# Context normalisation leaves TensorE: a transpose through DRAM and VectorE, K and Q stacked through DRAM, casts moved to ScalarE

## The chip, the cores and the metric

The kernel runs on one core of a Trainium2 chip. The metric is the device time of one launch in microseconds (us). The engines of a core run their own instruction streams and meet only at semaphores: TensorE (PE; PEld is its weight load), VectorE (DVE), ScalarE (ACT), GpSimd (POOL) and SyncE (SP), which here issues every DMA.

## The reference

For each of 16 samples b, two layers are computed, all in float32. x and ctx are 256 x 512 per sample (C = 256 rows, N = 512 columns).

```python
# layer 0, non-local block; theta, phi, g have 128 outputs
theta = theta_w @ x + theta_b;  phi = phi_w @ ctx + phi_b;  g = g_w @ ctx + g_b
W  = theta.T @ phi / 512                     # 512 x 512
y  = (W @ g.T).T
x1 = batchnorm(w_w @ y + w_b) + x            # 256 x 512
# layer 1, 16 heads of 32, tokens are the 256 rows
a  = layernorm(ctx) * gamma + beta           # over the 512 columns
Q = x1 @ Wq.T;  K = a @ Wk.T;  V = a @ Wv.T
P = softmax(Q K^T / sqrt(32) with mask)      # per head, 256 x 256
out = x1 + tanh(gate) * ((P V) @ Wo.T)
```

## The kernel before, in words

Every product of float32 matrices is made of three matmuls on halves: a value is cut into a high part (a cast to the float32r type) and a low part (the value minus its high part), and `product` (line 916) adds high x high, high x low and low x high. So nearly each operand costs a cast, which names end in `H_done`, and a subtraction, `L_done`.

The order of the work is written by hand in `turn(cb, nb, pb)`, once for each engine. One turn attends for sample cb (current), projects K, Q, V of sample nb = cb + 1, and prepares sample pb = cb + 2 (context, its statistics, phi and g, theta, and the normalised context). Turn (none, 0, 1) comes first, then 14 turns with all three samples (cb = 0 to 13), then (14, 15, none) and (15, none, none). There are so 15 turns that prepare a sample, 14 of them beside an attention.

TensorE in a full turn: 16 `scores_t` (head k of cb, lines 1079), with K, Q projections (`k_tile`, `q_tile`), `attend` and the layer 0 products put between them; then the last `q_tile`, 4 matmuls of V and `attend(3)`; then `scores(0)` to `scores(15)` of nb (line 1042), which only serve to find each row's maximum, with the rest of V (`v_matmuls`) and 12 output matmuls (`o_matmuls`) after scores 0 to 9, `phi_g` after scores 11 and 12, `a_transposed` after 13 (line 925: eight 128 x 128 transposes of the normalised context `cin` into PSUM banks D0 and D1), `theta` after 14, and 12 output matmuls at the end. `scores(8)` and `scores(0)` wait for `half_in[1]` and `half_in[0]`: the DMAs that have filled half of `kst` and `qst`.

`kst` and `qst` hold, per head, rows 0 to 31 high, 32 to 63 and 64 to 95 a second copy or the low part, so that one matmul of 97 rows does all three products and the mask. K and Q come out of TensorE with the heads of a group side by side on 128 partitions (`ks`, `qs`; `qs` and the phi and g operand share the tile `gp`), and each head has to be moved to partitions 0 to 31. Before the change `k_move` and `q_move` (ACT, line 541) copy the high part, 4 instructions for a half of K or Q; `low_rows` (SP, line 255) copies the low part by 4 DMAs; `high_again` (SP, line 262) copies the stacked high part to its second place by one DMA of 256 KB. SP issues in its written order and each issue waits for its own semaphores.

`normalise` (ACT, lines 459 and 464) makes the normalised context in place in `cin` with 4 instructions, late in the turn; TensorE transposes it; `a_transposed_out` (ACT, line 480) takes it out of PSUM with gamma and beta into `a32`, and line 486 cuts the high part `aT`. `a32` is also `o32`, the attention's output.

`phi_g_high` (DVE: bias add line 653, cast line 659) empties the banks C0 and C1 that `phi_g` filled; `theta` writes C0 and so waits for `pg32_done`, the first bias add. `maxima_rows` (DVE, lines 816 and 818) cuts the transposed maxima. `attended` (DVE) casts the attention output at line 769.

```python
after(pe, pg32_done, s, 1)                     # theta(s), before its matmuls into C0
after(pe, half_in[n // 8], nb, HALF_IN)        # scores(n), for n of 0 and 8
```

## Time and profile before

| | |
|---|---|
| median of 3 runs | 772.22 us (771.47 to 772.63) |
| the profiled execution | 771.48 us |
| its span, first to last instruction | 769.6 us |
| mean granted TensorE clock | 0.995 of full |
| PE busy | 752.9 us, 98% |
| DVE busy | 587.5 us, 76% |
| ACT busy | 517.6 us, 67% |
| POOL busy | 355.6 us, 46% |
| DMA | 64.73 MB, queue share 30.8% of 16 engines |

The span is what lies between the first and the last instruction; the profiled execution took 1.9 us more. PE's busy time counts matmuls that are pipelined, so a single matmul's duration is longer than the time until the next can start; the chain of work shows what each really adds.

### The profile page before, as it was taken

The numbers are of one execution on the slowest core, as the hardware profiler recorded it, in microseconds if no ns is written. First come the engines' busy times: TensorE is split into PE (matmuls) and PEld (weight loads), VectorE is DVE, ScalarE is ACT, GpSimd is POOL, SyncE is SP. The second block draws the span as 40 slices with busy tenths as digits, with TensorE's granted clock in tenths as the row PEclk, the third lists the DMA queues.
The fourth block names the chain that finished last, engine by engine and source line by source line (L and its number), as shares of the span: only waits on it lengthen the run. The fifth ranks groups of instructions, "written<-read, shape, count | busy, mean of one in ns | idle before, by whom it ended". The sixth has DMA issues, their size and how long they took to land.

```text
span 769.6 us, 17826 instructions
## 1 busy us (share of the span) xinstructions
PE 752.9 (98%) x6024; PEld 642.4 (83%) x6024; DVE 587.5 (76%) x1016; ACT 517.6 (67%) x870; POOL 355.6 (46%) x363
## 2 busy tenths in 40 slices
PE   6988999999999999999999999999999999999998
PEld 6877888888889888888888889888888888889875
DVE  7667777867878687777968778787787968787686
ACT  5576867667585766867667585776758677586733
POOL 4354455445445453455455445553444545445501
PEclk9999999999999999999999999999999999999999
DMA  8341513224141332413224142322513134150221
GB/s 272 93 114 41 127 57 87 54 69 123 56 110 49 94 79 69 123 56 89 49 74 118 56 123 61 85 63 69 123 56 96 43 88 105 63 130 30 58 56 56
DMA packets 33686, 64.73 MB, mean 84 GB/s; under 512 B 7410, under 2 KB 9090, under 8 KB 31618
## 3 DMA queue, kind: packets, MB, share of 16 engines
q1 hardware_dynamic: 33666, 64.46, 30.8%
q8 instruction: 12, 0.20, 0.1%
q14 instruction: 8, 0.07, 0.0%
HBM read 21.90 MB, written 8.40 MB: 39 GB/s over the span
## 4 chain that ended last, share of the span: by engine, by line
PE 91%; DVE 3%; DMA 2%; ACT 1%; SPq 1%; issue 1%; ACTq 0%; DVEq 0%
PE D L916 23%; PE C L916 22%; PE E L916 11%; PE ST L1079 8%; PE PV L1103 8%; PE ST L1042 5%; PE PV L1113 3%; PE D L1042 3%; PE PV L975 2%; PE C L1000 2%; PE D L925 2%; DMA qst<-qst 1%; SPq L255 1%; PE PV L1056 1%; ACT kst L541 1%
## 5 line engine op out<-in xcount | busy, mean ns | idle before, releaser
L420 POOL TENSOR_TENSOR pts<-pt 128x256 f32<-128x256 f32 x240 | 174.9, 742 | 216.8 <-ACT pt L515 142.6
L515 ACT ACTIVATE pt<-ST 128x512 f32<-128x512 f32 x248 | 138.9, 587 | 106.4 <-PE ST L1079 106.4
L753 DVE RECIPROCAL rec<-PV 128x256 f32<-128x256 f32 x62 | 109.0, 1758 | 26.1 <-PE PV L1113 22.2
L809 DVE TENSOR_REDUCE nmx<-ST 128x2 f32<-128x512 f32 x160 | 106.7, 683 | 11.6 <-PE ST L1042 10.4
L916 PE MATMUL C<-wv,cs 128*128 128x512 f32 x384 | 109.3, 396 | 0.0
L916 PE MATMUL D<-cs,wk 128*128 128x256 f32 x768 | 101.1, 281 | 0.0
L916 PE MATMUL D<-xs,wq 128*128 128x256 f32 x768 | 100.7, 281 | 0.0
L916 PE MATMUL E<-wo,os_ 128*128 128x512 f32 x360 | 99.7, 399 | 0.1
L1079 PE MATMUL ST<-qst,kst 99*128 99x256 f32 x496 | 96.5, 292 | 0.0
L916 PEld LDWEIGHTS D<-cs,wk 128*128 128x128 f32 x768 | 95.0, 188 | 0.2
L916 PEld LDWEIGHTS D<-xs,wq 128*128 128x128 f32 x768 | 94.9, 188 | 0.0
L1079 PEld LDWEIGHTS ST<-qst,kst 99*128 99x128 f32 x496 | 75.2, 190 | 16.2 <-ACT pt L515 7.0
L541 ACT ACTIVATE qst<-gp 32x512 fp32r<-32x512 f32 x128 | 80.7, 630 | 4.1
L541 ACT ACTIVATE kst<-ks 32x512 fp32r<-32x512 f32 x128 | 80.4, 628 | 2.7
L809 DVE TENSOR_REDUCE nmx<-D 128x2 f32<-128x512 f32 x96 | 63.2, 688 | 13.0 <-PE D L1042 13.0
L916 PEld LDWEIGHTS E<-wo,os_ 128*128 128x128 f32 x360 | 62.4, 189 | 9.8 <-DVE res L829 0.4
L916 PEld LDWEIGHTS C<-wv,cs 128*128 128x128 f32 x384 | 64.4, 189 | 6.3
L1042 PE MATMUL ST<-kst,qst 97*128 97x256 f32 x320 | 67.0, 293 | 0.2
L1103 PE MATMUL PV<-pt,vt 128*32 128x256 f32 x992 | 66.4, 385 | 0.0
L399 POOL TENSOR_TENSOR os_<-a,os_ 128x512 fp32r<-128x512 f32 x30 | 38.9, 1297 | 57.1 <-DVE os_ L769 57.1
L1042 PEld LDWEIGHTS ST<-kst,qst 97*128 97x128 f32 x320 | 56.0, 191 | 9.8 <-DVE nmx L809 1.1
L736 DVE TENSOR_TENSOR ks<-D,ks 128x512 fp32r<-128x512 f32 x32 | 22.1, 692 | 50.1 <-ACT ks L526 50.1
(123 smaller groups left out, 1219.2 us busy)
## 6 DMA issues: line engine op xcount, KB each, us to landing
cin<-ctx SPq DMA_DIRECT2D x16, 512.0 KB, 3.7
xin<-x SPq DMA_DIRECT2D x16, 512.0 KB, 4.5
kst<-ks SPq DMA_DIRECT2D x128, 64.0 KB
kst<-kst SPq DMA_DIRECT2D x32, 256.0 KB
qst<-gp SPq DMA_DIRECT2D x128, 64.0 KB
qst<-qst SPq DMA_DIRECT2D x32, 256.0 KB
out<-res SPq DMA_DIRECT2D x15, 512.0 KB, 3.0
pt<-wkT SPq DMA_DIRECT2D x1, 1024.0 KB, 8.0
```

Source lines behind the costliest of these rows:

```text
L399: pool.tensor_tensor(os_[:, 1, 2 * i:2 * i + 2, :], o32[:, 2 * i:2 * i + 2, :], os_[:, 0, 2 * i:2 * i + 2, :].bitcast(F32), ALU.subtract). ...
L420: pool.tensor_tensor(pts[:, k % 4, :], pt[:, k % 8, 0:C], pt[:, k % 8, C:2 * C], ALU.add).then_inc(pts_done[0], 1)
L515: act.activation(pt[:, k % 8, :], TB[k % len(TB)][:, :], ACT.Exp, scale=SCALE).then_inc(exp_done[0], 1)
L541: act.activation(dst[0:DH, n:n + 2, :], src[DH * j:DH * j + DH, 0, 2 * half:2 * half + 2, :].bitcast(F32), ACT.Copy).then_inc(moved[half][ ...
L736: dve.tensor_tensor(dst, bank_[:, :].rearrange("p (a t) -> p a t", a=2), hi.bitcast(F32), ALU.subtract).then_inc(done[0], 1)
L753: dve.reciprocal(rec[:, :], src[:, C:2 * C]).then_inc(rec_done[0], 1)
L809: dve.tensor_reduce(nmx[:, :, n], SB[n][:, :].rearrange("p (a s) -> p a s", a=2), AX.X, ALU.max, negate=True).then_inc(max_done[0], 1)
L916: last = pe.matmul(dst, left(a, k), right(b, k), start=(n == 0), stop=(n == len(jobs) - 1))
L1042: last = pe.matmul(SB[n][:, t * C:(t + 1) * C], qst[0:R_MASK + 1, n, t * P:(t + 1) * P], kst[0:R_MASK + 1, n, :], start=True, stop=True)
L1079: last = pe.matmul(TB[k % len(TB)][:, s * C:(s + 1) * C], kst[0:R_ALL, n, s * P:(s + 1) * P], qst[0:R_ALL, n, :], start=True, stop=True)
L1103: pe.matmul(dst[DH * j:DH * j + DH, 0:C], vt[:, s, DH * h:DH * h + DH], pt[:, (g % 2) * 4 + j, s * C:(s + 1) * C], start=(s == 0), stop=(s ...
L1113: last = pe.matmul(dst[DH * j:DH * j + DH, C:2 * C], ones[:, :], pts[:, j, :], start=True, stop=True)
```

## The change

1. TensorE's eight transposes of the normalised context in each turn are removed. ACT's `normalise_apart` writes the normalised context to `xhat` (in the tile `pg32`) instead, earlier in the turn (after `q_high(1)`) and with its 32-column blocks reordered; `store_xhat` writes it to DRAM (`xb`, 512 KB), `shuffle` reads it back by 4 DMAs in pieces of 512 bytes into `a32`, and `transposed` (DVE, after `maximum(10)`) transposes 32 x 32 blocks into `cin`. `a_transposed_out` then reads `cin`. Sample 0 keeps TensorE's way.
2. K and Q are stacked through DRAM: for each half, `store_part` writes the high and the low part (256 KB each) to `kb` or `qb`, and `load_rows` reads three copies of 256 KB to partitions 0 to 31, 32 to 63 and 64 to 95. ACT's 16 moves a turn, the 16 low copies and the 4 second copies of SP go.
3. Casts go from DVE to ACT: those of phi and g (`phi_g_cast`), of the attention output (`o_high`) and of the maxima (`m_high`), and ACT cuts `aT`'s high part later.
4. SP's order changes: both halves of K are stored first, `load_x` comes earlier, and `store_xhat` stands ahead of `stack_q(nb, 1)`; `load_c` waits for `a32_done` in place of the transposes. POOL's `make_rstd` stands ahead of `out_low(1)`.
5. `scores` uses four PSUM banks in turn for all 16 heads, as the transposes no longer need D0 and D1.

```diff
--- before.py
+++ after.py
@@ -138,6 +138,10 @@
         o32 = a32
+        xhat = pg32[:, :, :].rearrange("p (k a) c -> p k (a c)", k=KC)
+        xhatT = cin[:, :, :].rearrange("p k n -> p (k n)").rearrange("p (d c) -> p d c", d=KN)
+        xb = nc.dram_tensor("xb", (C, N), F32, kind="Internal").ap()
+        kb, qb = (nc.dram_tensor(n, (2, 2, P, 2 * C), F32, kind="Internal").ap() for n in ("kb", "qb"))
@@ -152,7 +156,7 @@
-        SB = [(DB + ST)[n % 4] if n < 10 else ST[n % 2] for n in range(H)]
+        SB = [(DB + ST)[n % 4] for n in range(H)]
@@ -178,11 +182,13 @@
-        HALF_IN = (2 * 5 + 1) * 16
+        xb_stored, shuffled, xT_done = sem("xb_stored", 16), sem("shuffled", 64), sem("xT_done", 1)
+
+        HALF_IN = (2 * 3 + 1) * 16
...
         half_in = [sem(f"half{i}_in", HALF_IN) for i in range(2)]
-        k_moved = [sem(f"k_moved{i}", 4) for i in range(2)]
-        q_moved = [sem(f"q_moved{i}", 4) for i in range(2)]
+        kH_out, kL_out = [sem(f"kH_out{i}", 16) for i in range(2)], [sem(f"kL_out{i}", 16) for i in range(2)]
+        qH_out, qL_out = [sem(f"qH_out{i}", 16) for i in range(2)], [sem(f"qL_out{i}", 16) for i in range(2)]
@@ -238,7 +244,7 @@
-                after_plain(sp, aT_full, s, 0)
+                after_plain(sp, a32_done, s, 0)
@@ -247,20 +253,25 @@
-            def low_rows(s, half, dst, low, row, done):
-
+            def store_part(s, half, part, src, dst, done, out_):
+
+                after_plain(sp, half_in[half], s, 0)
                 after_plain(sp, done, s, half + 1)
-                d = dst[:, :, :].rearrange("p (f j g) t -> p f j g t", f=2, j=4)
-                for j in range(4):
-                    sp.dma_start(d[row:row + DH, half, j, :, :].bitcast(F32),
-                                 low[DH * j:DH * j + DH, 2 * half:2 * half + 2, :].bitcast(F32)
-                                 ).then_inc(half_in[half][0], 16)
-
-            def high_again(s, half, dst, row, moved):
-
-                after_plain(sp, moved[half], s, 4)
-                sp.dma_start(dst[row:row + DH, 8 * half:8 * half + 8, :].bitcast(F32),
-                             dst[0:DH, 8 * half:8 * half + 8, :].bitcast(F32)).then_inc(half_in[half][0], 16)
+                sp.dma_start(dst[half, part],
+                             src[:, part, 2 * half:2 * half + 2, :].rearrange("p g c -> p (g c)").bitcast(F32)
+                             ).then_inc(out_[half][0], 16)
+
+            def load_rows(half, dst, row, src, part):
+                sp.dma_start(dst[row:row + DH, 8 * half:8 * half + 8, :].rearrange("p (j g) c -> p j (g c)", j=4).bitcast(F32),
+                             src[half, part].rearrange("(j d) c -> d j c", d=DH)).then_inc(half_in[half][0], 16)
+
+            def store_k(s, half):
+                store_part(s, half, 0, ks, kb, KH_done, kH_out)
+                store_part(s, half, 1, ks, kb, KL_done, kL_out)
+
+            def store_q(s, half):
+                store_part(s, half, 0, qs, qb, QH_done, qH_out)
+                store_part(s, half, 1, qs, qb, QL_done, qL_out)
@@ -269,11 +280,34 @@
                              ).then_inc(half_in[half][0], 16)
-                low_rows(s, half, kst, ks[:, 1, :, :], 2 * DH, KL_done)
+                after_plain(sp, kH_out[half], s, 16)
+                load_rows(half, kst, 0, kb, 0)
+                load_rows(half, kst, DH, kb, 0)
+                after_plain(sp, kL_out[half], s, 16)
+                load_rows(half, kst, 2 * DH, kb, 1)
             def stack_q(s, half):
-                low_rows(s, half, qst, qs[:, 1, :, :], DH, QL_done)
-                high_again(s, half, qst, 2 * DH, q_moved)
+                after_plain(sp, qH_out[half], s, 16)
+                load_rows(half, qst, 0, qb, 0)
+                load_rows(half, qst, 2 * DH, qb, 0)
+                after_plain(sp, qL_out[half], s, 16)
+                load_rows(half, qst, DH, qb, 1)
+
+            def store_xhat(s):
+
+                after_plain(sp, xhat_done, s, 2)
+                after_plain(sp, shuffled, s, -64)
+                sp.dma_start(xb.rearrange("(k p) n -> p k n", p=P), xhat).then_inc(xb_stored[0], 16)
+
+            def shuffle(s, cb):
+                after_plain(sp, xb_stored, s, 0)
+                after_plain(sp, aL_done, s, 0)
+                if cb is not None:
+                    after_plain(sp, oL_done, cb, 2)
+                for r in range(4):
+                    sp.dma_start(a32[DH * r:DH * r + DH, :, :].rearrange("j d (b i) -> j (d b i)", i=DH)
+                                 .rearrange("j (b n) -> j b n", n=P),
+                                 xb.rearrange("(b j) (r n) -> r j b n", j=DH, r=4)[r]).then_inc(shuffled[0], 16)
@@ -309,20 +343,28 @@
                 if nb is not None:
-                    stack_k(nb, 0)
+                    store_k(nb, 0)
+                    if cb is None:
+                        stack_k(nb, 0)
+                    store_k(nb, 1)
+                    if pb is not None and cb is not None:
+                        load_x(pb)
...
                         stack_k(nb, 1)
-                    high_again(nb, 0, kst, DH, k_moved)
-                    if pb is not None and cb is not None:
-                        load_x(pb)
+                    else:
+                        stack_k(nb, 0)
+                    store_q(nb, 0)
...
                         stack_k(nb, 1)
-                    high_again(nb, 1, kst, DH, k_moved)
+                    store_q(nb, 1)
+                    if pb is not None:
+                        store_xhat(pb)
...
-
+                    if pb is not None:
+                        shuffle(pb, cb)
@@ -421,9 +463,12 @@
                             out_low(0)
+                    if pb is not None:
+                        make_rstd(pb)
...
                 if pb is not None:
-                    make_rstd(pb)
+                    if cb is None:
+                        make_rstd(pb)
@@ -464,6 +509,27 @@
+            def normalise_apart(s):
+
+                after(act, nmean_done, s, 1)
+                after(act, pgL_done, s, 0)
+                for k in range(KC):
+                    act.activation(xhat[:, k, :].rearrange("p (r d i) -> p r d i", r=4, d=KN),
+                                   cin[:, k, :].rearrange("p (d r i) -> p r d i", r=4, d=KN),
+                                   ACT.Identity, bias=nmean[:, k:k + 1]
+                                   ).then_inc(centred[0], 1)
+                after(act, rstd_done, s, 1)
+                for k in range(KC):
+                    after(act, centred, s, k + 1)
+                    act.activation(xhat[:, k, :], xhat[:, k, :], ACT.Identity, scale=rstd[:, k:k + 1]
+                                   ).then_inc(xhat_done[0], 1)
+
+            def phi_g_cast(s, i):
+                after(act, pg32_done, s, i + 1)
+                act.activation(gpv[:, 2 * i:2 * i + 2, :, 0, :],
+                               pg32[:, 2 * i:2 * i + 2, :].rearrange("p m (w c) -> p m w c", w=2), ACT.Copy
+                               ).then_inc(pgH_done[0], 1)
@@ -475,16 +541,23 @@
                 for d in range(KN):
-                    if d % 2 == 0:
+                    if is_first(s):
                         after(act, aT_full, s, d // 2 + 1)
-                    act.activation(a32[:, d, :], DB[d // 2][:, (d % 2) * C:(d % 2) * C + C], ACT.Identity,
+                        normal = DB[d // 2][:, (d % 2) * C:(d % 2) * C + C]
+                    else:
+                        after(act, xT_done, s, 0)
+                        normal = xhatT[:, d, :]
+                    act.activation(a32[:, d, :], normal, ACT.Identity,
...
                                    scale=vec[:, V_LG + d:V_LG + d + 1]).then_inc(a32_done[0], 1)
-                    if d % 2:
-                        after(act, a32_done, s, d + 1)
-                        after(act, pg_full, s, 2)
-                        act.activation(aT[:, 0, d - 1:d + 1, :], a32[:, d - 1:d + 1, :], ACT.Copy
-                                       ).then_inc(aH_done[0], 1)
+                    if is_first(s) and d % 2:
+                        a_high(s, d // 2)
+
+            def a_high(s, i):
+                after(act, a32_done, s, 2 * i + 2)
+                after(act, pg_full, s, 2)
+                act.activation(aT[:, 0, 2 * i:2 * i + 2, :], a32[:, 2 * i:2 * i + 2, :], ACT.Copy
+                               ).then_inc(aH_done[0], 1)
@@ -533,22 +606,22 @@
-                def move(dst, src, half, j, done, moved):
-
-                    after(act, ST_full, nb, 8 * half - 8)
-                    after(act, done, nb, half + 1)
-                    n = 8 * half + 2 * j
-                    act.activation(dst[0:DH, n:n + 2, :], src[DH * j:DH * j + DH, 0, 2 * half:2 * half + 2, :].bitcast(F32),
-                                   ACT.Copy).then_inc(moved[half][0], 1)
-
-                k_move = lambda half, j: move(kst, ks, half, j, KH_done, k_moved)
-                q_move = lambda half, j: move(qst, qs, half, j, QH_done, q_moved)
...
+
+                def o_high(i):
+                    after(act, O_full, cb, 0)
+                    after(act, o32_done, cb, 2 * i + 2)
+                    act.activation(os_[:, 0, 2 * i:2 * i + 2, :], o32[:, 2 * i:2 * i + 2, :], ACT.Copy
+                                   ).then_inc(oH_done[0], 1)
+
+                def m_high(half):
+                    after(act, mT_full, nb, half + 1)
+                    after(act, mrow_in, nb, 32 * half)
+                    act.activation(mrow[:, 0, :], PV[0:H // 2, 0:C], ACT.Copy).then_inc(mH_done[0], 1)
@@ -574,25 +647,20 @@
                     exp(k)
-                    if projects:
-                        k_move(0, k - 8)
+                if attends and projects:
+                    o_high(0)
...
                     q_high(0)
-                    q_move(0, 0)
-                    q_move(0, 1)
                 exp(12)
-                if projects:
-                    q_move(0, 2)
-                    q_move(0, 3)
...
                     q_high(1)
-                    for j in range(4):
-                        k_move(1, j)
-                    for j in range(4):
-                        q_move(1, j)
+                if pb is not None:
+                    normalise_apart(pb)
+                if attends and projects:
+                    o_high(1)
@@ -605,9 +673,17 @@
                     x_high(pb)
-                    normalise(pb)
+                if projects:
+                    m_high(0)
+                if pb is not None:
                     a_transposed_out(pb, cb)
+                    for i in range(2):
+                        phi_g_cast(pb, i)
+                    for i in range(2):
+                        a_high(pb, i)
                     theta_high(pb)
+                if projects:
+                    m_high(1)
@@ -648,7 +724,17 @@
+            def transposed(s):
+
+                after(dve, cH_done, s, 1)
+                after(dve, cL_done, s, 1)
+                after(dve, shuffled, s, 0)
+                dve.transpose(xhatT, a32[:, :, :].rearrange("p d (b i) -> p (d b i)", i=DH)
+                              .rearrange("p (b d i) -> p d b i", d=KN, i=DH)).then_inc(xT_done[0], 1)
             def phi_g_out(s, i):
+                if not is_first(s):
+                    after(dve, xb_stored, s, 0)
@@ -664,7 +750,6 @@
                 phi_g_out(s, i)
-                phi_g_cast(s, i)
@@ -762,11 +847,6 @@
                                               ALU.subtract).then_inc(last_oL_done[0], 1)
-                    elif g % 2:
-                        i = g // 2
-                        after(dve, O_full, cb, 0)
-                        after(dve, o32_done, cb, g + 1)
-                        dve.tensor_copy(os_[:, 0, g - 1:g + 1, :], o32[:, g - 1:g + 1, :]).then_inc(oH_done[0], 1)
@@ -813,7 +893,6 @@
                     after(dve, mrow_in, nb, 32 * half)
-                    dve.tensor_copy(mrow[:, 0, :], PV[0:H // 2, 0:C]).then_inc(mH_done[0], 1)
@@ -872,6 +951,9 @@
                     maximum(10)
+                if pb is not None:
+                    transposed(pb)
+                if projects:
@@ -916,11 +998,9 @@
-            def a_transposed(s_, nb):
+            def a_transposed(s_):
...
                 for d in range(KN):
-                    if d % 2 == 0 and nb is not None:
-                        after(pe, max_done, nb, 9 + d // 2)
@@ -955,7 +1035,7 @@
             phi_g(0, 1, None)
-            a_transposed(0, None)
+            a_transposed(0)
@@ -1035,7 +1115,7 @@
                     elif n >= 4:
-                        after(pe, max_done, nb, n - 3 if n < 12 else n - 1)
+                        after(pe, max_done, nb, n - 3)
@@ -1216,8 +1296,6 @@
                         phi_g(pb, n - 11, nb)
-                    if pb is not None and n == 13:
-                        a_transposed(pb, nb)
...
                 if pb is not None and attends:
```

## Rows read from the trace of the kernel before

**Rows 1.** The page: busy us of each engine (share) xinstructions, and the chain's shares.
```profile
PE 752.9 (98%) x6024; PEld 642.4 (83%) x6024; DVE 587.5 (76%) x1016; ACT 517.6 (67%) x870; POOL 355.6 (46%) x363
...
PE 91%; DVE 3%; DMA 2%; ACT 1%; SPq 1%; issue 1%; ACTq 0%; DVEq 0%
```

**Rows 2.** The chain of work in one full turn: start us, us, what.
```profile
378.76 0.88 PE D L925 x8
...
379.88 1.39 PE C L916 x6
```

**Rows 3.** Timeline of PE: scores(8) of three turns, then theta.
```profile
50.66 0.74 PE L1042 MATMUL D<-kst,qst 97*128 97x256 f32 x4 [1.91 <-DMA qst<-qst]
...
143.33 0.50 PE L1042 MATMUL D<-kst,qst 97*128 97x256 f32 x2 [0.44 <-DMA qst<-qst]
...
372.72 0.40 PE L1042 MATMUL D<-kst,qst 97*128 97x256 f32 x2
...
379.71 1.55 PE L916 MATMUL C<-xs,thw 128*128 128x512 f32 x6
```

**Rows 4.** Timeline of SP's issues, second half of one full turn.
```profile
362.47 0.71 SPq L269 DMA_DIRECT2D kst<-mask_bias  x1
363.30 2.44 SPq L255 DMA_DIRECT2D kst<-ks  x4
...
369.29 0.55 SPq L262 DMA_DIRECT2D qst<-qst  x1
...
386.75 0.39 SPq L242 DMA_DIRECT2D cin<-ctx  x1
```

**Rows 5.** Stretches: us, five engines' busy us (count), granted clock, DMA share, GB/s.
```profile
367.25:371.75 4.50, 4.50 (x24) 3.82 (x24) 4.44 (x8) 2.33 (x5) 1.95 (x2) 1.00 0.79 175
...
386.50:388.00 1.50, 1.50 (x15) 1.50 (x14) 0.84 (x3) 0.35 (x1) 0.50 (x1) 1.00 0.92 339
388.25:390.50 2.25, 2.25 (x27) 1.95 (x29) 1.06 (x3) 1.33 (x4) 1.44 (x2) 1.00 0.64 233
```

**Rows 6.** DMA issues by line: KB each, median us from issue to landing.
```profile
cin<-ctx SPq DMA_DIRECT2D x16, 512.0 KB, 3.7
...
out<-res SPq DMA_DIRECT2D x15, 512.0 KB, 3.0
...
out<-res SPq DMA_DIRECT2D x2, 256.0 KB, 2.0
```

**Rows 7.** Timeline of ACT and DVE, same turn: the last Q tile's halves.
```profile
362.85 0.59 ACT L526 ACTIVATE gp<-D 128x512 fp32r<-128x512 f32 x1
...
363.48 0.69 DVE L736 TENSOR_TENSOR gp<-D,gp 128x512 fp32r<-128x512 f32 x1 [0.94 <-ACT gp L526]
```

**Rows 8.** Groups of instructions by shape: busy us, mean ns | idle before.
```profile
L753 DVE RECIPROCAL rec<-PV 128x256 f32<-128x256 f32 x62 | 109.0, 1758 | 26.1 <-PE PV L1113 22.2 <-issue 3.4 <-PE PV L1108 0.5
...
L541 ACT ACTIVATE kst<-ks 32x512 fp32r<-32x512 f32 x128 | 80.4, 628 | 2.7
...
L459 ACT ACTIVATE cin<-cin,nmean 128x512 f32<-128x512 f32 x32 | 21.4, 716 | 15.9 <-issue 15.9
...
L659 DVE CAST gp<-pg 128x512 fp32r<-128x512 f32 x32 | 15.4, 480 | 1.0
...
L689 DVE TENSOR_TENSOR cs<-cin,cs 128x1024 fp32r<-128x1024 f32 x1 | 1.2, 1220 | 0.0
```

**Rows 9.** Timeline of DVE from maximum(10) to the first bias add, same turn.
```profile
375.44 0.68 DVE L809 TENSOR_REDUCE nmx<-ST 128x2 f32<-128x512 f32 x1
376.04 0.40 DVE L816 CAST mrow<-PV 8x256 fp32r<-8x256 f32 x1
376.47 0.41 DVE L818 TENSOR_TENSOR mrow<-PV,mrow 8x256 fp32r<-8x256 f32 x1
376.81 1.27 DVE L809 TENSOR_REDUCE nmx<-ST 128x2 f32<-128x512 f32 x2
378.01 0.67 DVE L653 TENSOR_TENSOR pg<-C,bias_pg 128x512 f32<-128x512 f32 x1
```

## The prediction

> **What bounds the kernel now.** I read the page's busy times first: PE is busy 98% of the span [rows 1], so time is saved only by giving PE fewer instructions or by ending a wait of PE, and lost by every new wait of PE. The chain of work comes second: 91% of it lies on PE [rows 1], and in a full turn all of it, so what a PE instruction is worth is what it adds there: the eight transposes add 0.88 us [rows 2], though each has a longer duration by itself. Third, I looked for what PE waits for when it does wait: in a few turns scores(8) waits 0.44 us for the DMA that fills `qst`, and in the first turn 1.91 us [rows 3]. So the second half of the stacking is already just in time, before anything is added to it. Fourth, the timelines of SP, ACT and DVE around that place and around theta give the slack of the new steps. The granted clock is at its full level in these stretches [rows 5], and nothing in the change makes PE idle long, so I leave it there.
>
> The sum is made against the profiled execution, 771.5 us (span 769.6 and 1.9 around it), which is 0.7 us under the median of the runs, 772.2.
>
> **Removed from PE.** 15 turns lose eight transposes: 15 x 0.88 = 13.2 us less, if nothing else moves.
>
> **The wait of theta.** This is the first place where it is given back. theta writes C0 and needs the first bias add of DVE (line 653), and DVE has a new instruction before it. In the shown turn maximum(10) begins at 375.44 and, as the next instruction follows 0.60 later, hands over at 376.04; the cast and the subtraction of the maxima take until 376.81, maxima 11 and 12 until 378.01, the bias add until 378.68 [rows 9]. theta starts at 379.71 on the timeline of PE [rows 3] (379.88 in the chain's count [rows 2]), so DVE has about 1.0 us to spare. In the new order the cast goes (0.43 us from start to start) and the block transpose of 1024 columns comes. The trace has no such transpose. The nearest row is DVE's subtraction of 128 x 1024 from SBUF, 1.22 us; below it stand two casts of 512 columns, 0.96 us; above it the dear operation, the reciprocal, at 1.76 us for 256 columns, four of which would be 7.0 us [rows 8]. I take 1.22, as the operation moves each element once as the subtraction does, and treat the far end as a rival. DVE is then later by 1.22 - 0.43 = 0.79, PE is earlier by 0.88, together 1.67 against 1.0 of slack: theta waits 0.6 to 0.7. I take 0.62: 15 x 0.62 = 9.3 us. At 0.96 the wait is 0.36, 5.4 us in all.
>
> The subtraction of the maxima now waits for ACT's cast, but ACT has no other work there once its moves and the late `normalise` are gone. PE's theta is the only one that sees DVE's delay: scores(14) needs only maximum(10).
>
> **The stacking of the second half.** This is the term that decides. Bytes first: a half of K or Q costs 256 KB of low parts and 256 KB of second copy before; after, 512 KB of stores and 768 KB of loads. Between the last Q tile and scores(8) the queue must now carry the K loads (768 KB), the Q stores (512 KB), the store of the normalised context (512 KB, since SP has it ahead of `stack_q(nb, 1)`), and the Q loads (768 KB), some of which wait for others to land. Step by step in the shown turn:
>
> K's half can't start earlier than before: its mask row waits for the last scores_t and is issued at 362.47, the next DMA at 363.30 [rows 4]. I count three K loads at 0.55 us an issue, as the similar copy at 369.29 [rows 4], until 365.0. The first bytes move about 1.5 us after an issue (the context load issued at 386.75 moves bytes in the stretch from 388.25 [rows 4, 5]), so from 364.8. The price of 256 KB: from DRAM to 128 partitions the context load moved 524 KB in 2.25 x 0.64 = 1.44 us of all 16 engines, 0.72 for 256 KB; the stack copies of before, SBUF to 32 partitions, moved 787 KB in 4.50 x 0.79 = 3.56 us, 1.19 for 256 KB [rows 5]. A load from DRAM to 32 partitions has one side of each, and I take the middle, 0.95. Three loads: 364.8 + 2.85 = 367.65. A store to DRAM moved 509 KB in 1.50 x 0.92 = 1.38 us, 0.69 for 256 KB [rows 5]. The Q stores can be issued from 365.0, as ACT and DVE have the halves at 363.44 and 364.17 [rows 7], and move behind the loads: 368.35 and 369.05. The context store's source is ready at 363.44 + 4 x 0.71 = 366.3 [rows 7, 8], so SP issues it ahead of the Q loads without much waiting, and its 1.4 us end at 370.45. A Q load may be issued when the high store has landed; a store of 256 KB lands 2.0 us after its issue [rows 6], 0.9 of it before the bytes and 0.6 after them less the 0.69 between, so I count 0.6 after the last byte: 368.95, and three issues end at 370.6. Their bytes start when the queue is free, 370.45, and end at 373.3. The context load lands in the stretch in which its bytes end (386.75 + 3.7 = 390.45 [rows 4 to 6]), which I count as 0.1 us after the last byte; the stack copies need up to about 1.1 (bytes end by 371.75 [rows 5], scores(8) is at 372.72 and waits in some turns [rows 3]); I take 0.6: 373.9. scores(8) would start at 372.72 [rows 3]. PE waits 1.2 us.
>
> With the cheap ends throughout (0.72 a load, 0.1 to land) the last byte is at 371.95 and the landing at 372.05: no wait. With the dear ones (1.19, 1.1) they are 374.74 and 375.85: 3.1 us. In 14 full turns: 14 x 1.2 = 16.8 us, bounds 0 and 43. What stands behind the waiting matmul on PE is everything, so a wait is paid in full; the Q halves are set by ACT and DVE, which are not delayed by it within the turn. The last stacking turn has no context store and loses nothing.
>
> The Trainium skill (SBUF — State Buffer, "Door 1: The DMA port swizzle") says that 32 adjacent partitions reach only 8 of 16 DMA ports. That speaks against this change, as by it loads to 32 partitions from DRAM would go at the pace of the stack copies of before, whose 221 GB/s of engine time agree; the wait would be the 3.1 us above and the total some 809 us.
>
> **The first half.** Q's first halves reach SP at about 357.6 and 358.3. Store, landing 2.0 later, three issues, first byte 1.5 after the first issue, 2.85 of bytes: about 364.1, landing at 364.2 to 365.2 for scores(0) at 364.6. A lateness here is not added, as it moves scores(8) to the same side of the wait above.
>
> **The first turn.** scores(8) waits 1.91 us behind ACT's sixteen moves [rows 3]; they go (0.63 each [rows 8]), the stores and loads can start some 2 us sooner, so I book a gain of 1.9.
>
> **Moves of casts and ACT.** ACT loses 16 x 0.63 = 10.1 us a turn [rows 8] and gains six casts of 0.4 to 0.65, about 3.3; it is off the path either way. DVE loses some 2.6 us of casts a turn, but only the one before theta's bias add lies on PE's path. phi's and g's casts now run after `a_transposed_out` on ACT and GpSimd's low parts end near 382.7, against 384.6 when the next turn's first product needs them: 1.9 us of cover; if the shuffle or the DVE transpose is late by more than that, PE waits there too. `shuffle` (512 KB in small pieces, issued by 373) lands at about 376 to 377 where DVE comes to its transpose at 376.0 plus PE's wait; covered. Four PSUM banks for scores 10 to 15: PE's waits for maxima there are small already; nothing.
>
> **Sum.** 771.5 - 13.2 + 9.3 + 16.8 - 1.9 = 782.5; I say 783 us.
>
> **Rivals.**
> (a) Faster: the DMA queue keeps up. If the Q loads have landed by 372.7, which needs loads of at most 0.75 us each or stores and loads that overlap in the queue, the 16.8 fall away: 771.5 - 13.2 + 9.3 - 1.9 = 765.7, and with a cheap DVE transpose 762; were theta's wait hidden as well, 756.4. For it: the engines moved 360 GB/s with 128 partitions. Against it: not one stage of the chain has slack, and scores(8) waits in some turns as it is. Chance 0.35. It decides at an average wait under 0.3 us a turn.
> (b) About no change: a wait at scores(8) of 0.3 to 0.5 us, 770 to 773 us. Chance 0.08.
> (c) The 32-partition loads cost 1.19 us each, or the DVE transpose costs twice its row: 14 x 3.1 in place of 14 x 1.2, 809 us; the transpose alone at 2.44 adds 15 x 1.22 = 18, 801. (At the reciprocal's pace, 7.0 us, it would be 15 x 5.8 = 87 us more; I give that 0.02 of the 0.12, as every other DVE row of 512 columns takes 0.5 to 0.75 us, and leave it out of the range.) For it: the only row with 32 partitions. Chance 0.12 for anything over 800.
> (d) My forecast, PE waits at scores(8) by 0.5 to 2.5 us: 773 to 800. Chance 0.45.
>
> **How the numbers follow.** Changes under 0.2% (1.5 us) can't be told from none in a measurement of this kernel. Slower is (d) and (c), 0.57; the same is (b), 0.08; faster is (a), 0.35. Cases of both signs hold much, so the range goes from (a) with the theta wait partly hidden, 758, to (c) at the price of the 32-partition row, 808; the forecast's own range is 773 to 800.
>
> **What would show it.** In the changed kernel: no line 925 after the first sample; a wait of PE (or its weight load) for a DMA into `qst` at scores(8) in nearly every full turn, 1.2 us each, and little before scores(0); a wait of theta (C bank, operands `xs` and `thw`) for DVE's bias add of about 0.6 us; the block transpose at 1.2 us; the DMA queue without a gap from about 365 to 373 of that turn's clock, and 256 KB loads to 32 partitions at about 0.95 us. It is wrong if scores(8) does not wait (then rival (a)), if loads to 32 partitions run as fast as to 128, or if the context store does not hold up the Q loads behind it.

## The result: 8.7% slower, far beyond the forecast

| | before | changed |
|---|---|---|
| median of 4 runs | 772.42 us (771.47 to 773.76) | 838.75 us (834.70 to 845.27) |
| ratio | | 1.0865 (95%: 1.0788 to 1.0943) |
| profiled execution, span | 771.48, 769.6 us | 845.27, 843.5 us |
| mean granted TensorE clock | 0.995 | 0.966 |
| DMA: moved, share of 16 engines | 64.73 MB, 30.8% | 130.79 MB, 56.8% |
| PE busy | 98% | 91% |

The direction was forecast; the time, 838.75 us, lies outside the range of 758 to 808. The profiled execution happens to be the slowest of the four.

The page of the changed kernel, parts 3 and 4 (queue: packets, MB, share of 16 engines; then the chain's shares), against [rows 1]:

```profile
q1 hardware_dynamic: 84786, 130.53, 56.8%
...
PE 58%; DMA 25%; DVE 8%; SPq 6%; issue 3%; ACT 1%; DVEq 0%; ACTq 0%
PE D L998 16%; DMA qb<-gp 13%; PE C L998 12%; DMA qst<-qb 9%; PE E L998 9%; PE ST L1159 6%; SPq L265 4%; PE PV L1183 4%; DVE nmx L889 3%; PE D L1122 3%; PE ST L1122 2%; PE PV L1055 2%; DMA kst<-kb 2%; DVE cin L732 2%; PE PV L1193 2%
```

The chain was 91% PE; now a quarter of it is two transfers, Q's stores and Q's loads. The issues with their landing times (KB each, median us from issue to landing) say which part of that is waiting in the queue:

```profile
kb<-ks SPq DMA_DIRECT2D x64, 256.0 KB, 2.0
qb<-gp SPq DMA_DIRECT2D x64, 256.0 KB, 4.8
```

The same store of 256 KB lands after 2.0 us for K, which finds the queue empty, and after 4.8 for Q, which stands behind loads of K (both medians). The forecast gave Q's first-half store 2.0. The waits of PE (us in total, times, longest):

```profile
PE D L1122 <- DMA qst<-qb: 50.9, 26, 3.1
...
PE C L998 <- DVE pg L739: 4.8, 12, 0.4
```

L1122 is the scores' line, 1042 before. In the 14 full turns PE idles 45.2 us in 23 such waits, 3.2 us a turn. The larger part stands at scores(0), which waits in every one of these turns, 1.5 to 2.8 us and 31.3 us in all; scores(8) waits in nine of them, 0.3 to 2.4 us and 13.9 us in all, 1.0 a turn on the mean. In the kernel before, only one of the 14 has such a wait, the 0.44 us in [rows 3]. Here is a full turn on PE, with both waits and theta's:

```profile
404.70 0.50 PE L1122 MATMUL D<-kst,qst 97*128 97x256 f32 x2 [1.78 <-DMA qst<-qb]
...
414.47 0.50 PE L1122 MATMUL D<-kst,qst 97*128 97x256 f32 x2 [1.49 <-DMA qst<-qb]
...
421.31 1.67 PE L998 MATMUL C<-xs,thw 128*128 128x512 f32 x6 [0.40 <-DVE pg L739]
...
426.56 1.12 PE L1055 MATMUL PV<-gp 128*128 128x256 f32 x8
```

SP's issues in that turn, to be held against [rows 4], and the stretches of the DMA queue (length, five engines' busy us, clock, DMA share, GB/s):

```profile
390.86 0.39 SPq L254 DMA_DIRECT2D xin<-x  x1
391.54 0.70 SPq L280 DMA_DIRECT2D kst<-mask_bias  x1
392.37 1.31 SPq L265 DMA_DIRECT2D kst<-kb  x3
395.92 1.06 SPq L260 DMA_DIRECT2D qb<-gp  x2
399.16 1.27 SPq L265 DMA_DIRECT2D qst<-qb  x3
400.71 0.67 SPq L280 DMA_DIRECT2D kst<-mask_bias  x1
401.47 1.33 SPq L265 DMA_DIRECT2D kst<-kb  x3
402.98 0.84 SPq L260 DMA_DIRECT2D qb<-gp  x2
404.24 0.37 SPq L300 DMA_DIRECT2D xb<-pg  x1
408.85 1.27 SPq L265 DMA_DIRECT2D qst<-qb  x3
```

```profile
400.00:416.00 16.00, 12.73 (x83) 9.77 (x82) 9.87 (x15) 7.24 (x11) 6.82 (x7) 1.00 1.04 246
402.00:407.00 5.00, 3.22 (x33) 2.29 (x23) 3.97 (x5) 2.75 (x5) 1.72 (x3) 1.00 1.06 216
391.00:399.00 8.00, 8.00 (x85) 6.70 (x78) 5.75 (x14) 4.14 (x9) 4.54 (x6) 1.00 0.91 264
```

From 400 to 416 the 16 engines are busy without a pause. The high store of the second half is issued at 402.98 and the load that waits for it at 408.85, 5.9 us later; scores(8) starts at 414.47, another 5.6 us later. The first half has the same picture from 391 to 399: the load of x and K's three loads are ahead of Q's stores. The halves also follow each other without a gap: Q's first-half loads are issued from 399.16 and scores(0) sees them landed at 404.70, while K's second-half loads, issued from 401.47, stand behind them in the one queue.

The price of the change by turns, from the starts of the first product of phi and g (`PV<-gp`): a full turn takes 643.3/14 = 45.95 us before and 704.7/14 = 50.3 after, 61.4 us in all. The first turn adds 5.3 (53.5 against 48.2), the end 2.6, and 4.5 come before the first product (it starts at 18.9 against 14.3). The first turn and the stretch before it have to be taken together, 9.9 us. In this execution VectorE's last low part of gp took 5.04 us beside GpSimd's 4.5 us subtraction of wk, and PE waited 5.2 us for it; in the execution of before it took 0.69, GpSimd's subtraction ran a little later beside VectorE's `x`, two instructions that took 4.8 us, and PE waited 3.4 us for those inside the first turn. In the other kernels below the first product starts at 14.2 to 14.5 us, as before.

### The profile page after: what moved, and what is told of

Read it like the earlier page. It is cut to its first block, busy times and chain, and to the rows that moved or that the text cites. A ratio compares the mean times of both kernels' runs of the same rounds, so it can differ in the third digit from the quotient of the medians.

```text
span 843.5 us, 17530 instructions
## 1 busy us (share of the span) xinstructions
PE 765.3 (91%) x5904; PEld 644.9 (76%) x5904; DVE 581.9 (69%) x939; ACT 411.7 (49%) x706; POOL 352.4 (42%) x363
## 2 busy tenths in 40 slices
DMA packets 84806, 130.79 MB, mean 155 GB/s; under 512 B 8610, under 2 KB 25650, under 8 KB 84786
## 3 DMA queue, kind: packets, MB, share of 16 engines
q1 hardware_dynamic: 84786, 130.53, 56.8%
## 4 chain that ended last, share of the span: by engine, by line
PE 58%; DMA 25%; DVE 8%; SPq 6%; issue 3%; ACT 1%; DVEq 0%; ACTq 0%
PE D L998 16%; DMA qb<-gp 13%; PE C L998 12%; DMA qst<-qb 9%; PE E L998 9%; PE ST L1159 6%; SPq L265 4%; PE PV L1183 4%; DVE nmx L889 3%; PE D L1122 3%; PE ST L1122 2%; PE PV L1055 2%; DMA kst<-kb 2%; DVE cin L732 2%; PE PV L1193 2%
## 5 line engine op out<-in xcount | busy, mean ns | idle before, releaser
L889 DVE TENSOR_REDUCE nmx<-D 128x2 f32<-128x512 f32 x128 | 87.6, 688 | 61.7 <-PE D L1122 61.1
L998 PE MATMUL C<-wv,cs 128*128 128x512 f32 x384 | 118.6, 423 | 0.0
L889 DVE TENSOR_REDUCE nmx<-ST 128x2 f32<-128x512 f32 x128 | 87.5, 686 | 37.0 <-PE ST L1122 36.7
L1122 PE MATMUL D<-kst,qst 97*128 97x256 f32 x256 | 57.6, 311 | 58.7 <-DMA qst<-qb 50.9
L1122 PEld LDWEIGHTS D<-kst,qst 97*128 97x128 f32 x256 | 46.6, 203 | 78.5 <-DMA qst<-qb 47.8
L998 PE MATMUL E<-wo,os_ 128*128 128x512 f32 x360 | 102.7, 408 | 0.2 <-DVE res L908 0.2
L412 POOL TENSOR_TENSOR cs<-cin,cs 128x1024 fp32r<-128x1024 f32 x15 | 35.6, 2375 | 98.1 <-ACT cs L496 98.1
L998 PEld LDWEIGHTS C<-wv,cs 128*128 128x128 f32 x384 | 70.5, 207 | 7.2
L426 POOL TENSOR_TENSOR gp<-pg,gp 128x512 fp32r<-128x512 f32 x30 | 38.3, 1295 | 67.3 <-ACT gp L529 67.3
L1122 PEld LDWEIGHTS ST<-kst,qst 97*128 97x128 f32 x256 | 50.9, 211 | 10.5
```

The costliest lines, as they stand in the source:

```text
L412: pool.tensor_tensor(cs[:, 1, :], cin[:, :, :].rearrange("p k n -> p (k n)"), cs[:, 0, :].bitcast(F32), ALU.subtract).then_inc(cL_done[0], 1)
L426: pool.tensor_tensor(gpv[:, 2 * i:2 * i + 2, :, 1, :], src, gpv[:, 2 * i:2 * i + 2, :, 0, :].bitcast(F32), ALU.subtract).then_inc(pgL_done ...
L889: dve.tensor_reduce(nmx[:, :, n], SB[n][:, :].rearrange("p (a s) -> p a s", a=2), AX.X, ALU.max, negate=True).then_inc(max_done[0], 1)
L998: last = pe.matmul(dst, left(a, k), right(b, k), start=(n == 0), stop=(n == len(jobs) - 1))
L1122: last = pe.matmul(SB[n][:, t * C:(t + 1) * C], qst[0:R_MASK + 1, n, t * P:(t + 1) * P], kst[0:R_MASK + 1, n, :], start=True, stop=True)
```

## The experiments

Medians are of several runs, and ratios are against the kernel before on the same chip.

| kernel | median us | ratio to before (95%) |
|---|---|---|
| stacking through DRAM alone | 825.92 | 1.0705 (1.0685 to 1.0726) |
| context's way and casts, old stacking | 821.28 | 1.0651 (1.0628 to 1.0674) |
| changed, context store behind Q's loads | 872.40 | 1.1297 (1.1267 to 1.1327) |
| changed, x load back | 856.68 | 1.1096 (1.1060 to 1.1132) |
| changed, no second copies | 775.95 | 1.0063 (1.0039 to 1.0086) |
| changed, kept warm | 829.49 | 1.0737 (1.0709 to 1.0765) |
| casts on ScalarE alone | 801.91 | 1.0386 (1.0360 to 1.0413) |
| split stacking | 770.63 | 0.9988 (0.9974 to 1.0002) |
| split stacking, VectorE's end shortened | 760.79 | 0.9856 (0.9831 to 0.9882) |

### The stacking alone

```diff
 # the kernel before, and of the change only: kb, qb, store_part, load_rows, SP's order of them; no moves on ACT
-                    if projects:
-                        k_move(0, k - 8)
...
+                    store_q(nb, 1)
+                    stack_q(nb, 1)
```

> The kernel before with K and Q stacked through DRAM alone; context transposed on TensorE and casts as before. Theory Q (the DMA queue is full of the stacking's own bytes, and PE waits at scores(0) and scores(8) for it): slower, about 800 us (790 to 815), with a PE wait of about 2 us before scores(0) in nearly every turn; the wait before scores(8) is smaller than in the changed kernel, as the 512 KB store of the context is not ahead of the Q loads. Theory X (the context's way through DRAM, its store ahead of the Q loads, the shuffle and theta's wait, costs most): 770 to 780 us.

825.92 us, slower even than theory Q said, and the stacking alone gives 54 of the changed kernel's 66 us. The waits of PE:

```profile
PE D L1038 <- DMA qst<-qb: 41.4, 29, 2.8
```

Twelve of the 14 full turns wait twice, about 1.5 us at scores(0) and 1.2 at scores(8), 2.6 us a turn. So scores(8) waits without any context store in the queue: that store, on which the forecast dwelt, is not the main load.

### The context's way and the casts with the old stacking

```diff
 # the changed kernel with k_move, q_move, low_rows and high_again in place of kb and qb
+                    stack_q(nb, 1)
+                    if pb is not None:
+                        store_xhat(pb)
+                        shuffle(pb, cb)
```

> The changed kernel with the stacking of before put back (moves on ScalarE, low copies, second copies), the context store and shuffle behind the last Q issue. Theory Q: faster than before, 762 to 768 us (13 us of transposes gone, some 6 to 9 given back by theta's wait of about 0.4 us a turn), few PE waits for DMA. Theory X: 800 us or more.

821.28 us: theory Q's number for this one was wrong, and theory X's was met. The waits for `qst` have gone from the full turns, as theory Q said, but PE now waits 2.4 us or more for theta in every one. The timelines of ACT, SP and DVE in a full turn show why:

```profile
387.04 2.59 ACT L595 ACTIVATE kst<-ks 32x512 fp32r<-32x512 f32 x4
389.66 2.60 ACT L595 ACTIVATE qst<-gp 32x512 fp32r<-32x512 f32 x4
```

```profile
394.96 0.37 SPq L287 DMA_DIRECT2D xb<-pg  x1
397.85 1.81 SPq L295 DMA_DIRECT2D a<-xb  x4
```

```profile
402.27 1.25 DVE L735 STREAM_TRANSPOSE cin<-a 128x1024 f32<-128x1024 f32 x1 [2.19 <-DMA a<-xb]
...
404.93 0.67 DVE L742 TENSOR_TENSOR pg<-C,bias_pg 128x512 f32<-128x512 f32 x1
```

```profile
405.66 1.66 PE L1001 MATMUL C<-xs,thw 128*128 128x512 f32 x6 [2.46 <-DVE pg L742]
```

ACT's eight moves of the second half, 5.2 us, are back ahead of the normalisation, so the normalised context is stored late, 6.4 us after scores(0) starts at 388.53, and from that store to the last piece of the shuffle it is 7.3 us; DVE stands before its transpose, and the bias add, and theta with it, stand behind. So each half of the change costs some 50 us alone, and together they cost 66. PE's waits for the stacking don't hide the context's lateness: in the kernel without second copies (below), where no full turn waits for `qst`, the store is issued 1.4 us after scores(0) starts (416.10, 414.71) and DVE finds the context there:

```profile
426.38 1.24 DVE L731 STREAM_TRANSPOSE cin<-a 128x1024 f32<-128x1024 f32 x1
```

What the context's way needs from the other half of the change is an ACT without the moves.

### The casts alone

```diff
 # the kernel before
+                if projects:
+                    m_high(0)
+                if pb is not None:
+                    for i in range(2):
+                        phi_g_cast(pb, i)
                     a_transposed_out(pb, cb)
                     theta_high(pb)
+                if projects:
+                    m_high(1)
```

> The kernel before with the casts of phi and g, of the attention output and of the maxima on ScalarE, nothing else changed. Prediction's view (no cast is on the path): 770 to 775 us. Rival: ScalarE still has its moves here and hands the attention output over later, so that TensorE waits: 780 us or more.

801.91 us, the rival. ACT still has its moves here and hands the casts over late. The waits of PE in this kernel, against none of these in steady turns before:

```profile
PE PV L995 <- DVE mrow L838: 13.7, 15, 2.3
PE ST L1062 <- DVE nmx L830: 5.0, 14, 0.4
PE PV L1123 <- DVE a L782: 3.7, 14, 0.3
```

The cast of the last maxima stands at the end of ACT's queue, and the next turn's first product waits 0.8 us for what comes of it. The forecast had booked casts at nothing "either way"; that holds for the changed kernel, where ACT's moves are gone, and not by itself.

### The context store behind Q's loads

```diff
+                    stack_q(nb, 1)
                     if pb is not None:
                         store_xhat(pb)
-                    stack_q(nb, 1)
```

> The changed kernel with one line moved: the context store is issued behind the Q loads of the second half. Theory Q in its narrow form (the context store is what makes scores(8) wait): the wait at scores(8), 1.3 to 1.8 us, goes, that at scores(0) stays at about 2 us, and the total falls to about 815 us unless the later shuffle holds VectorE's transpose. Rival: the shuffle lands some 3 us later, VectorE waits in front of its transpose, and the time is 835 to 860 us.

872.40 us; the rival's side, and beyond its range. PE's waits:

```profile
PE D L1122 <- DMA qst<-qb: 42.8, 24, 3.0
PE C L998 <- DVE pg L739: 37.1, 15, 3.0
```

The waits for `qst` fall by 8 us in all, 0.5 a turn, where the forecast had the store take 1.4 us of the queue, and theta waits 2.5 us in its turn, though PE still waits 2.7 us a turn for `qst`. So the store ahead of Q's loads costs little and is needed there.

### The load of x behind the first Q half

```diff
-                    if pb is not None and cb is not None:
-                        load_x(pb)
...
                     stack_q(nb, 0)
-                    if cb is None:
+                    if pb is not None:
                         load_x(pb)
```

> The changed kernel with the load of x (512 KB) issued behind the Q loads of the first half, as before the change, instead of ahead of the K loads of that half. Theory Q2 (the wait at scores(0) comes from the x load and three K loads that stand ahead of the Q stores in the queue): the wait at scores(0), 1.8 to 2.7 us, shrinks by about 1.4 us, that at scores(8) grows as the load now stands ahead of the second half; the total changes by less than 10 us either way. Rival: scores(0) waits by the chain of store, landing and three loads alone, and its wait stays.

856.68 us. The wait at scores(0) shrank, in the later turns to 0.5 to 0.9 us, and that at scores(8) grew to about 3 us. Bytes are moved from one wait to the other, and the sum grows from 3.2 to 3.9 us a turn; the total grew by 18 us, more than the 10 that was expected, part of it by the clock (0.958 on the mean). With the same bytes in a full queue, their order moved the waits and also changed their sum.

### Without the second copies

```diff
                 after_plain(sp, kH_out[half], s, 16)
                 load_rows(half, kst, 0, kb, 0)
-                load_rows(half, kst, DH, kb, 0)
...
                 load_rows(half, qst, 0, qb, 0)
-                load_rows(half, qst, 2 * DH, qb, 0)
```

> The changed kernel without the second copy of the high parts (one of three loads of each half of K and Q; the rows keep ones that are written at the start, so the scores lack two of their three products). Theory Q (bytes in the queue at 1.25 us for each 256 KB to 32 partitions set both waits): the wait at scores(0) falls by 1.2 to 2.4 us to nearly nothing, that at scores(8) too, and the total to 775 to 790 us. Rival L (the round trip's fixed latencies set the waits): the waits fall by no more than an issue's 0.5 us each, and the total stays over 820 us.

775.95 us, inside theory Q's range. This kernel leaves out two of the scores' three products, so it is a measurement and not a version to use. A third of the loads gone takes 63 of 66 us back; rival L, fixed latencies, would have left it over 820. PE's waits in this kernel:

```profile
PE C L997 <- DVE pg L738: 5.7, 14, 0.5
...
PE D L1121 <- DMA qst<-qb: 3.6, 1, 3.6
```

The waits for `qst` on PE are in the first turn alone. Two starts of `PV<-gp`, 45.91 us apart (45.79 on the mean of 14), against 45.95 before:

```profile
389.09 1.12 PE L1054 MATMUL PV<-gp 128*128 128x256 f32 x8
...
435.00 1.12 PE L1054 MATMUL PV<-gp 128*128 128x256 f32 x8
```

This also measures the rest of the change: with the queue out of the way, a turn gains 0.16 us where the forecast's terms said 0.88 - 0.62 = 0.26.

### Kept warm

```diff
+                    if n % 8 == 0:
+                        for _ in range(12):
+                            pe.transpose(SB[n][:, 0:P], ident[:, :], ident[:, :])
+                        after(pe, half_in[n // 8], nb, HALF_IN)
                     for t in range(2):
```

> The changed kernel with 12 idle transposes of the identity on TensorE ahead of its wait for the DMAs at scores(0) and at scores(8). Theory C (after a long wait the granted clock falls to half, and that adds to the waits): the mean granted clock rises from 0.97 to over 0.99 and the time falls by 10 to 20 us to 820 to 830. Rival: the clock is a side show; the time stays within 3 us or rises by the transposes' own time.

829.49 us, mean clock 0.994, within the 820 to 830 that was expected. The medians differ by 9 us, the 14 full turns of the two profiled executions by 11.5 (704.7 and 693.1). That is less than the clock costs in the changed kernel, as the twelve transposes take some 1.5 us in front of both waits of each turn, also where PE would have waited less or not at all. The full cost is in the changed kernel's own rows. In its 14 full turns there are ten stretches at a clock of 0.50, nine of 3.4 us and one of 6.8, that begin during or just behind ten of the 23 waits; at half speed they lose 18.7 us. The waits that ran into one were 1.7 to 2.8 us long, but not each of that length did: the wait of 2.26 us at scores(0) that ended at 204.38 did, and the one of the same length that ended at 355.61 did not. Here are a stretch behind a wait of 2.6 us and the one behind 355.61 (columns as above, the clock third from the right), and PE in the first, where four matmuls of 512 columns take 1.84 us in place of 1.09:

```profile
154.00:156.00 2.00, 2.00 (x8) 1.63 (x7) 0.73 (x2) 0.00 (x0) 0.51 (x1) 0.50 1.04 246
...
355.50:359.50 4.00, 3.89 (x21) 3.35 (x22) 2.73 (x5) 1.23 (x2) 1.30 (x1) 1.00 1.04 279
```

```profile
152.80 0.51 PE L1122 MATMUL D<-kst,qst 97*128 97x256 f32 x2 [2.60 <-DMA qst<-qb]
...
153.85 1.84 PE L998 MATMUL C<-wv,cs 128*128 128x512 f32 x4
```

### Two lists of prices

```diff
             sp.wait_ge(stored[0], 16 * (B - 1 + KC))
+            series(0, [(kb[i], pt[:, i, :]) for i in range(4)])                      # stores
+            series(1, [(pt[:, i, :], kb[i]) for i in range(4)])                      # to 128 partitions
+            series(2, [(pr(DH * (i % 2), i // 2), src(i)) for i in range(4)])        # 0-31, 32-63
+            series(3, [(pr(2 * DH * (i % 2), i // 2), src(i)) for i in range(4)])    # 0-31, 64-95
+            series(4, [(pr(DH * (i % 2) + 2 * DH, i // 2), src(i)) for i in range(4)])
```

> The kernel before with seven series of 256 KB transfers appended after its last output, each series waited for before the next: 4 stores to DRAM from 128 partitions; 4 loads to 128 partitions; 4 loads to partitions 0 to 63 (32 at a time); 4 loads to partitions 0 to 31 and 64 to 95 in turn; 4 loads to partitions 64 to 127 (32 at a time); 2 copies SBUF to SBUF from 0-31 to 32-63; 2 copies from 0-31 to 64-95. If the number of partitions sets the price: stores and loads to 128 partitions about 0.7 us for each 256 KB, loads to 32 partitions 1.2 us or more, whichever 32. If only which half of the partitions is in use counts: the series alternating between 0-31 and 64-95 moves nearly as fast as the one to 128. If partitions don't matter and the changed kernel's 1.25 us came from loads and stores mixed: all loads 0.7 us.

> The kernel before with series of 256 KB transfers appended after its last output: 4 stores; 4 loads to 128 partitions; 4 loads to partitions 0 to 63, two pieces of 2 KB in each; 4 pairs of 128 KB loads, to partitions 0 to 31 and 64 to 95; 4 loads to 32 partitions from 8 KB that are contiguous in DRAM. If the count of partitions sets the rate, 0 to 63 moves nearly as fast as 128 (0.7 to 0.8 us for 256 KB). If only the adjacent 64 partitions share their ports, as the Trainium skill's page on SBUF has it, 0 to 63 is as slow as 0 to 31 (1.2 us). Contiguous 8 KB in DRAM: 1.2 us if the SBUF side sets the price, 0.7 to 0.9 if the gather of 2 KB pieces does.

Each series moves 1.05 MB in four transfers of 256 KB (the pairs: eight of 128 KB). The stretches of the first list, each around a whole series, in the order of the diff:

```profile
768.75:772.00 3.25, 0.00 (x0) 0.00 (x0) 0.00 (x0) 0.00 (x0) 0.00 (x0) 0.50 0.85 323
773.00:777.00 4.00, 0.00 (x0) 0.00 (x0) 0.00 (x0) 0.00 (x0) 0.00 (x0) 0.50 0.80 262
778.00:783.50 5.50, 0.00 (x0) 0.00 (x0) 0.00 (x0) 0.00 (x0) 0.00 (x0) 0.50 0.89 191
785.00:790.00 5.00, 0.00 (x0) 0.00 (x0) 0.00 (x0) 0.00 (x0) 0.00 (x0) 0.50 0.90 210
791.50:796.75 5.25, 0.00 (x0) 0.00 (x0) 0.00 (x0) 0.00 (x0) 0.00 (x0) 0.50 0.94 200
```

and of the second: partitions 0 to 63; pairs of 128 KB to 0-31 and 64-95; 32 partitions with 8 KB contiguous in DRAM:

```profile
781.00:786.50 5.50, 0.00 (x0) 0.00 (x0) 0.00 (x0) 0.00 (x0) 0.00 (x0) 0.50 0.91 191
788.00:792.75 4.75, 0.00 (x0) 0.00 (x0) 0.00 (x0) 0.00 (x0) 0.00 (x0) 0.50 0.75 220
794.00:799.25 5.25, 0.00 (x0) 0.00 (x0) 0.00 (x0) 0.00 (x0) 0.00 (x0) 0.50 0.92 200
```

Length times share, over four, is the price of 256 KB in time of all 16 engines, the forecast's own measure. A store costs 0.69 us and a load to 128 partitions 0.80. A load to 32 partitions costs 1.22 us at 0-31 and 32-63, 1.23 at 64-127, and 1.21 with its source contiguous in DRAM; the two last series of the first list, copies from SBUF to SBUF, come to 1.24. Sixty-four adjacent partitions are no better, 1.25. One DMA after the other to 0-31 and 64-95 takes 1.12 at 256 KB each, 8% less; in pairs of 128 KB it takes 0.89 of the engines' time, though the four then last 1.1 us each, as the engines stand idle in between. In the middle of the series to 32 partitions the share reads full at some 200 GB/s: it does not tell that the engines are held up. In the changed kernel the stretch from 402 to 407, mostly loads to 32 partitions, moves 216 GB/s, 262/216 = 1.21 us for 256 KB (262 thousand bytes). So the price is about 1.2 us, the one of the SBUF-to-SBUF row that the forecast had.

### Two versions from what was learned

The split version puts only K through DRAM (in the turn shown above its last store is issued some 13 us before scores(0)), stacks Q as before, and lets DVE transpose behind the first bias add:

```diff
 # the changed kernel; stack_q, q_move as before the change; m_high back on DVE
-                if pb is not None:
-                    transposed(pb)
...
                     phi_g_high(pb, 0)
+                    transposed(pb)
```

> A version that may beat both: K stacked through DRAM (it is ready 13 us ahead of its use), Q stacked as before the change, the context's transpose through DRAM, but VectorE's block transpose behind the first bias add of phi and g, and the casts of the maxima back on VectorE. Theory Q: half of the stacking's new bytes, none of them on Q's late path, so few PE waits at scores(0) and scores(8); theta no longer waits. 13 us of transposes gone, some given back where the context comes late: 760 to 775 us. Rival: the context's round trip (store, shuffle, transpose) ends so late behind ScalarE's Q moves that VectorE waits in front of its transpose and TensorE behind it, as in the kernel with the old stacking: 790 us or more.

770.63 us, in the range of theory Q; the ratio's interval holds 1. No wait for `qst` in any full turn, but a turn still takes 45.8 us. PE's waits:

```profile
PE PV L1147 <- DVE nmx L902: 5.1, 16, 1.3
...
PE E L1009 <- DVE ms L874: 2.6, 14, 0.2
```

They are 0.2 us each in a turn and sit on DVE's long end of it. The last version shortens it:

```diff
 # the split version; the first maxima cast on ACT, theta_low a few instructions later
+                if projects:
+                    m_high(0)
...
-                    theta_low(pb)
+                    if cb is not None and not is_first(cb):   # next turn, behind ms
+                        theta_low(nb)
```

> The split version with VectorE's end of the turn shortened: the first cast of the maxima on ScalarE, and theta's low part behind the next turn's first small products instead of ahead of them. If VectorE's chain is what gave the transposes' 0.88 us back in the split version (TensorE waits 0.22 us for the last maximum and starts the wwT product some 0.5 us late for ms in each turn), a turn falls from 45.8 to 45.1 or 45.3 us and the total to 760 to 766 us. Rival: another wait (ScalarE's aT for the first K tile, or theta's low part for w_y) takes it, and the time stays at 770 us.

760.79 us, 0.9856 (0.9831 to 0.9882): 1.4% below the kernel before, with the interval clear of 1. Two starts of `PV<-gp`, 45.12 us apart where before has 45.85:

```profile
379.64 1.12 PE L1077 MATMUL PV<-gp 128*128 128x256 f32 x8
...
424.76 1.12 PE L1077 MATMUL PV<-gp 128*128 128x256 f32 x8
```

So a turn without the transposes can be 0.73 us shorter, against the 0.88 that they took, once neither the queue nor DVE takes it back.

## Why the prediction was wrong, point by point

- **Removed from PE, 0.88 us a turn.** Held: PE has 120 matmuls fewer, 15 x 8, the last version's turns are 0.73 shorter, and the kernel without second copies fits the difference of this term and the next.
- **DVE's block transpose, 1.22 us.** Measured 1.235 (15 times), from a row of another operation of the same width, so the size was a fortunate analogy. theta waits 0.40 us of PE idleness in most turns, where 0.62 was booked; with the gap in which the matmul before it ends, the no-second-copy turn (0.16 gained of 0.88) puts the whole of DVE's take at 0.72.
- **The second half's queue: this step failed, first by the price of a load.** Its mechanism, K's loads, Q's stores, the context store and Q's loads behind each other on one full queue, is what the timelines show. The price was wrong: "a load from DRAM to 32 partitions has one side of each, and I take the middle, 0.95". It is about 1.2 us, the price of the SBUF-to-SBUF row. The steps' own sum with 1.2: K's loads end at 364.8 + 3.6 = 368.4, the two stores and the context store at 371.2, Q's loads at 374.8, landing 375.4, a lateness of 2.7 us at scores(8) in place of 1.2. (The three parts that the forecast gave a store's 2.0 us, 0.9, 0.69 and 0.6, add up to 2.2; the queue, free at 370.45, set the start of Q's loads there, so nothing followed from it.) Measured, both waits of a turn together are 3.2.
- **The first half: this step failed too.** It was to bring "little before scores(0)", and that is where 31 of the 45 us stand. It is late by the same price and by the load of x and K's loads in front of Q's stores, for which the forecast gave the stores 2.0 us to land where they take 4.8 in the median. "A lateness here is not added" left out that the second half's loads stand behind the late first-half ones. In the turn shown, PE was ready for scores(0) at 402.92, which puts the forecast's first byte of K's second half at about 403.1; Q's first-half loads landed at 404.70, so with 0.6 us from last byte to landing K's bytes could start at 404.1, 1.0 us later. That is an estimate from the order of the issues. A wait at scores(0) in turn gives scores(8) time, so that scores(8) alone waits 1.0 us a turn, near the forecast's 1.2 by luck: the lateness that the forecast missed and the wait ahead of it that it missed nearly cancel there.
- **The clock, left out.** "Nothing in the change makes PE idle long" was false: the stretches at half clock lose 18.7 us in the 14 full turns, and none lies in these turns of the kernel before. The kept-warm kernel gets 9 to 12 us back.
- **The first turn, booked as a gain of 1.9.** With the stretch before it, it costs 9.9. PE waits 7.5 us at scores(0) and 3.1 at scores(8), where before it waits 1.9 at scores(8): the chain there is made of stores, 4.5 to 7 us each to landing, and of loads, one behind the other.
- **Casts, booked at nothing.** Right beside the other edits, wrong alone (30 us). The statement that ACT "is off the path either way" rested on busy time; the position in ACT's queue decided.
- **The shuffle, "covered".** It is, with ACT free of the moves: DVE finds the context in place both with and without waits of PE. With the old stacking it is late by more than 2 us.
- **The context store ahead of Q's loads, 1.4 us of queue.** Behind them it gives back 0.5 us a turn.

The terms again with what was measured: the profiled 771.5, plus 14 x (0.72 - 0.88) = -2.2 for the transposes, 45.2 of waits, 18.7 for the clock, 9.9 for the start with the first turn and 2.6 for the last turns make 845.7, against 845.3. The agreement is closer than the terms are known: a wait counts as idle only after the modelled end of the matmul ahead of it, which hides about 0.15 us each time, and part of what the half clock loses falls into time that PE would have waited.

By the Trainium skill (SBUF — State Buffer, "Door 1: The DMA port swizzle") 32 adjacent partitions, or 64 of one half, reach 8 of 16 ports. The series agree for both, 1.22 and 1.25 us for 256 KB against 0.80 to 128 partitions; transfers to the two halves in turn gained 8% at 256 KB each. The rival that was built on it (809 us) had the right price and missed the clock, the first turn and the first half.

## What to carry to other kernels

Price a transfer by the narrower of its two sides, and when a change turns copies in SBUF into stores and reloads, add up the bytes between the last producer and the first consumer, with those that the queue still has from the step before: a lateness that seems to be absorbed by one wait delays the next. Then ask what waits of that length do to the granted clock. A step priced at nothing because its engine has idle time must still be placed in that engine's queue, since casts that cost nothing in one order cost 30 us in another. When two halves of a change are each slow alone and cost less together than the sum, look for what one half takes out of the other's way: here the stacking took the moves off ACT, ahead of the context and the casts.

## What the runs showed of the hardware that was not expected

- Loads of 256 KB from DRAM to 32 partitions, or to partitions 0 to 63, take 1.2 us of the 16 DMA engines against 0.80 to 128 partitions and 0.69 for stores, while the share of the engines reads full at some 200 GB/s.
- Ten of 23 waits of PE, 1.7 to 2.8 us long, ran into 3.4 us or more at a granted clock of 0.50, and others of the same length did not; twelve idle transposes ahead of each wait kept the mean at 0.994.
- DVE's transpose of 32 x 32 blocks of float32, 128 x 1024, takes 1.235 us, as a subtraction of that size (1.22).
- DMAs with 512-byte pieces: from the issue of the store of 512 KB to the landing of its four reloads 7.3 us passed with the queue otherwise nearly empty.
